# Cross attention on one Trainium2 core: other places in the tensor engine's order for first-pass pairs, turned maxima and output product

## The chip, the core and the metric

The kernel runs on one core of one Trainium2 chip. The metric is the device time of one execution in microseconds. It is a whole two-layer network (cross attention, self attention, feed-forward and expert blocks); the change touches only the cross attention, which is called twice, once in each layer.

## The reference, cut to what matters

Each layer begins with attention of 2 x 256 queries over 2 x 4096 context rows, with 16 heads of width 16:

```
scores = einsum('bqhd,bkhd->bhqk', q, k) / sqrt(16)   (+ mask, or + a bias linear in q - k in layer 1)
probs  = softmax(scores, axis=-1)
out    = einsum('bhqk,bkhd->bqhd', probs, v)
```

So there are 32 units of work per layer (2 batches x 16 heads), each of 256 queries x 4096 keys. The kernel calls such a unit a head, numbers it g = 0 to 31, and so does this text.

## The kernel before

Every engine has its own in-order program, written out by hand; semaphores connect them. `cross_attention` has one program for the tensor engine (TensorE, PE in the profile), ScalarE (ACT), VectorE (DVE), GpSimd (POOL) and the DMA queue.

**First pass** (`pass1`, L1172). For each head the exact maximum of every query's scores is found first. The 2 x 4096 scores of 128 queries are cut in N1 = 8 units u. A unit is one pair of matmuls, 128 queries x 1024 keys; the two matmuls have 64 rows each and run beside each other in the array. The pairs write `ps1`, which has two buffers (u % 2). VectorE takes the maximum of a unit (`take_max`, L1339), after the eighth the greatest of all (`greatest`, L1343, into `cwhole`). Pair u waits until `mx` is at least 8g + u - 1: the maximum of pair u - 2, the last user of its buffer, must be done.

**Turned maxima** (`turn_c`, L1185). GpSimd splits the maxima in three bf16 parts with four small chained operations (`c_rows`, L1098 to L1101). The tensor engine turns them (two transposes), ScalarE copies them into three rows of the query stack `qst` (`copy_c`, L1295). From then on the second pass yields scores less their maximum. The turn for head g + 1 stands in head g.

**Second pass** (`pass2`, L1204), 16 steps u = 0 to 15 per head. A step is two matmuls of 128 keys x 256 queries into one of three slots of `ps2`. ScalarE takes the exponential of the step (L1303, 512 columns) into `probs`. The semaphore `probs_ready` counts these, `c_ready` the copied maxima.

**Output** (`pv_group`, L1218). Four groups of eight fp32 products per head, 32 columns of the array each, accumulate `ps_o` (16 matmul records per group). ScalarE copies it to `o_sb` (`copy_o`, L1291). The **output product** (`finish` of the tensor engine, L1228, four records) sums the four partial outputs and turns them, and ScalarE copies the result to `raw` (L1309). VectorE divides later.

**Slots.** The turned maxima and the output product need room in `ps2`. At step TURN_AT = 7 the output product goes into half of one slot and the turned maxima into another. The tensor engine waits for both copies at steps 9 (`raw_ready`) and 10 (`c_ready`).

**Order.** `head` writes the tensor engine's order out. Let S be a second-pass step, P0 to P7 the first-pass pairs, V a group of the output, F the output product, T the turned maxima. A head in the middle (g = 1 to 29) runs, before the change:

```
S0 P6 P7 S1 S2 V S3 S4 S5 P0 P1 S6 V P2 S7 F T P3 S8 S9 S10 V S11 P4 P5 S12 S13 S14 V S15
```

P6 and P7 belong to head g + 1, P0 to P5 to head g + 2 (NEXT = 6: six pairs are run two heads ahead). The first V belongs to head g - 1, as does F. The lists that fix this are LAST_SUMS_AT, SUMS_AT, PASS1_AT, NEXT_AT, and FIRST_NEXT_AT for head 0. Heads 0, 30 and 31 have parts of it. The other engines follow the same order by the same constants: VectorE takes maxima NEXT to 7 of head g + 1, then the greatest, then maxima 0 to NEXT - 1 of head g + 2.

Of the kernel before, what the change touches and what calls it, by code (L numbers as in the profile page):

```python
# [297 lines left out]
N1 = QT * NC1  # L298
# [1 line left out]
TAIL = (NC1 - 1) * W1  # L300
CONSTANT_ROWS_AT = (8, 10, 12, 13)
KEY_CUTS = (0, 3, 5, 7, 9)
NEXT = 6


def unit_of(u):
# [664 lines left out]
def cross_attention(pr, buffers, weight=None, loading=None, scratch=None):  # L971
# [5 lines left out]
    NG = B * H  # L977
    N2 = KT // 2
    GROUP = 4
    NPV = N2 // GROUP  # L980

    TURN_AT, FIRST_TURN_AT = 7, 14
    SCORES2 = tuple((u + 2 * (u > TURN_AT)) % 3 for u in range(N2))
    FIRST_SCORES2 = tuple((u + 2 * (u > FIRST_TURN_AT)) % 3 for u in range(N2))
    F_SLOT, C_SLOT, FIRST_C_SLOT = (TURN_AT + 1) % 3, (TURN_AT + 2) % 3, (FIRST_TURN_AT + 2) % 3
    C_STEPS = 4
    NK = 16 * len(KEY_ROWS)
    kst, qall, vall, k_in = buffers.kst, buffers.qall, buffers.vall, buffers.k_in
# [2 lines left out]
    with ExitStack() as st:  # L991
# [15 lines left out]
        sc2, probs_ready, pv, o_copied, o_turned, raw_ready, o_done = (pr.sem(st, n) for n in (  # L1007
            "scores2", "probs_ready", "pv_done", "o_copied", "o_turned", "raw_ready", "o_done"))
# [26 lines left out]
        with nc.Block() as block:  # L1035
# [115 lines left out]
            def _(pe):  # L1151
# [24 lines left out]
                def turn_c(g, place=""):  # L1176

                    if place == "before":
                        pe.wait_ge(c_first, CHAIN)
                    else:  # L1180
                        pe.wait_ge(c_steps, C_STEPS * g)
                        pe.wait_ge(probs_ready, N2 * (g - 1) + (FIRST_TURN_AT if place == "first" else TURN_AT))
                    turned = ps_first_c if place == "first" else ps_c
                    for qt in range(QT):
                        mm = pe.transpose(turned[:, qt * P:(qt + 1) * P], cp[:, qt, :], pr.cb("identb"))  # L1185
                    mm.then_inc(c_turned, 1)

                def pass2(g, m, b, u, place):

                    first, last = place == "first", place == "last"  # L1190
                    scores = FIRST_SCORES2 if first else SCORES2
                    if u == 0:
                        pe.wait_ge(c_ready, g + 1)
                    if u == TURN_AT + 2 and not first:
                        pe.wait_ge(raw_ready, g)
                    elif u == TURN_AT + 3 and not first and not last:
                        pe.wait_ge(c_ready, g + 2)
                    elif u == (FIRST_TURN_AT if first else TURN_AT) + 1:
                        pe.wait_ge(probs_ready, N2 * g + u)
                    elif not (first and u < 3):  # L1200
                        pe.wait_ge(probs_ready, N2 * g + u - 2)
                    for x in range(2):
                        kt = 2 * u + x
                        mm = pe.matmul(ps2[:, scores[u], x, :], kst[:, m, kt * P:(kt + 1) * P], qst[:, m, :],  # L1204
                                       start=True, stop=True)
                    mm.then_inc(sc2, 1)
# [16 lines left out]
                def finish(g, b):  # L1223

                    pe.wait_ge(o_copied, g + 1)
                    pe.wait_ge(probs_ready, N2 * g + N2 + (TURN_AT - 1 if not (isinstance(g, int) and g == NG - 1) else 0))
                    for qt in range(QT):
                        mm = pe.matmul(ps_f[:, qt, :], o_sb[:, b, qt * P:(qt + 1) * P], pr.cf("sel4"),  # L1228
                                       start=True, stop=True)
                    mm.then_inc(o_turned, 1)  # L1230

                def head(g, h, m, b, place):


                    last, first = place == "last", place == "first"
                    nearest, second = not last, not last and place != "last but one"
                    for u in range(N2):
                        pass2(g, m, b, u, place)
                        if u == LAST_SUMS_AT and not first:
                            pv_group(g - 1, 1 - b, NPV - 1)  # L1240
                        if u in SUMS_AT:
                            pv_group(g, b, SUMS_AT.index(u), first)
                        if u == TURN_AT and not first:
                            finish(g - 1, 1 - b)
                        if u == (FIRST_TURN_AT if first else TURN_AT) and not last:
                            turn_c(g + 1, place)
                        if first and u < 6:
                            pass1(g + 1, (m + 1) % NBUF, u + 2)
                        if u == PASS1_AT and nearest and not first:
                            for i in range(NEXT, N1):  # L1250
                                pass1(g + 1, (m + 1) % NBUF, i)
                        for i in range(NEXT):
                            if u == (FIRST_NEXT_AT if first else NEXT_AT)[i] and second:
                                pass1(g + 2, (m + 2) % NBUF, i)

                LAST_SUMS_AT, SUMS_AT = 2, (6, 10, 14)
                PASS1_AT, NEXT_AT, FIRST_NEXT_AT = 0, (5, 5, 6, 7, 11, 11), (7, 8, 9, 11, 13, 15)
                if made_here:
                    pe.wait_ge(*loading)
                    for b in range(B):  # L1260
# [22 lines left out]
                all_heads(pe, head)  # L1283
                pv_group(NG - 1, 1, NPV - 1)
                finish(NG - 1, 1)

            @block.scalar
            def _(act):
                def copy_o(g, b):
                    act.wait_ge(pv, NPV * (g + 1))  # L1290
                    nc.scalar.copy(o_sb[:, b, :], ps_o).then_inc(o_copied, 1)  # L1291

                def copy_c(g, m, turned):
                    act.wait_ge(c_turned, g + 1)
                    nc.scalar.copy(qst[CROW:CROW + NPIECE, m, :], turned[0:NPIECE, :]).then_inc(c_ready, 1)  # L1295

                def head(g, h, m, b, place):
                    scores = FIRST_SCORES2 if place == "first" else SCORES2
                    for u in range(N2):
                        act.wait_ge(sc2, N2 * g + u + 1)  # L1300
                        if u % GROUP == 0 and not (place == "first" and u < SLOTS):
                            act.wait_ge(pv, NPV * g + u // GROUP - SLOTS // GROUP + 1)
                        nc.scalar.activation(probs[:, u % SLOTS, :, :], ps2[:, scores[u], :, :], ACT.Exp).then_inc(  # L1303
                            probs_ready, 1)
                        if u == COPY_AT and place != "first":
                            copy_o(g - 1, 1 - b)
                        if u == TURN_AT and place != "first":
                            act.wait_ge(o_turned, g)
                            nc.scalar.copy(raw[:, :, 1 - b, ds((h - 1 if b == 0 else h) * (DH + 1), DH + 1)],  # L1309
                                           ps_f[:, :, 0:DH + 1]).then_inc(raw_ready, 1)  # L1310
                        if u == (FIRST_TURN_AT if place == "first" else TURN_AT) and place != "last":
                            copy_c(g + 1, (m + 1) % NBUF, ps_first_c if place == "first" else ps_c)

                COPY_AT = 3
                if made_here:
                    for b in range(B):
                        act.wait_ge(q_direct, b + 1)
                        nc.scalar.activation(qfirst[:, b, :], ps2[:, b, 0, :], ACT.Identity, scale=0.25).then_inc(
                            qf_ready, 1)
                    for j in range(C):  # L1320
                        act.wait_ge(q_made, j + 1)
                        nc.scalar.activation(qwhole[:, j, :],
                                             (ps2[:, 2, :, :].rearrange("p x q -> p (x q)"), ps_o_whole)[j],
                                             ACT.Identity, scale=0.25).then_inc(q_read, 1)
                else:
                    for q in range(2 * C):
                        act.wait_ge(buffers.k_out[q], 16 * NB)
                copy_c(0, 0, ps_c)
                all_heads(act, head)
                copy_o(NG - 1, 1)  # L1330

            @block.vector
            def _(dve):
# [19 lines left out]
                def head(g, h, m, b, place):  # L1353

                    if place == "last":
                        return
                    for u in range(2 if place == "first" else NEXT, N1):
                        take_max(g + 1, 1 - b, u)
                    greatest(g + 1, 1 - b)
                    for u in range(NEXT if place != "last but one" else 0):  # L1360
                        take_max(g + 2, b, u)
# [1761 lines left out]
```

## Time and profile before

| | |
|---|---|
| median of 3 runs | 1620.11 us (1619.65 to 1620.88) |
| the profiled execution, device time | 1619.07 us |
| its span, first to last instruction | 1617.2 us |
| mean granted tensor-engine clock | 0.979 |
| busy: PE / DVE / ACT / POOL | 95% / 65% / 54% / 21% |
| cross attention of layer 0 | about 255 to 616 us of the span |
| cross attention of layer 1 | about 1070 to 1437 us of the span |

PE is the tensor engine's matmuls, PEld its weight loads, DVE VectorE, ACT ScalarE, POOL GpSimd. A busy PE is not PE at its peak: matmuls are pipelined and their ends are modelled, so start-to-start distances say more than durations. An "idle before" entry is the time that an engine stood idle ahead of the instruction, and what ended it.

### The profile page before, as it was taken

How to read it: one execution, taken by the hardware profiler on the slowest of the kernel's cores; microseconds unless marked ns; L12 is line 12 of the kernel's file. 1: busy time of each engine (PE TensorE's matmuls, PEld its weight loads, DVE VectorE, ACT ScalarE, POOL GpSimd, SP SyncE). 2: the span in 40 equal slices, each digit the busy share in tenths (PEclk: the TensorE clock that was granted, in tenths of full speed). 3: DMA queues.
4: the chain of work that ended last, by engine and by line, in shares of the span. 5: the costliest groups of instructions: out<-in, count | busy, mean ns of one | idle time of the engine just before them, and what ended most of it. 6: DMA issues, size and time to landing. Idle time of an engine off the chain costs nothing. (4 is left out here: it accounts for less than half of the span.)

```text
span 1617.2 us, 36725 instructions
## 1 busy us (share of the span) xinstructions
PE 1528.6 (95%) x12509; PEld 907.3 (56%) x12509; DVE 1057.9 (65%) x1619; ACT 874.3 (54%) x1910; POOL 339.9 (21%) x623
## 2 busy tenths in 40 slices
PE   9999998999999997998999999879999999989596
PEld 4444443444444444674758999724444444446396
DVE  6777788888888864748552111278888888826611
ACT  3222225888888884732632111238888888856232
POOL 1422221111111111020203444141111111100063
PEclk9999999999999999999989999989999999999798
DMA  6568762545545556200048999845455455303085
GB/s 214 179 207 234 217 184 79 95 83 82 92 81 85 92 95 175 45 1 1 2 165 269 323 314 316 261 84 95 84 82 92 77 88 88 53 2 106 14 243 136
DMA packets 158310, 207.45 MB, mean 128 GB/s; under 512 B 32135, under 2 KB 130433, under 8 KB 151157
## 3 DMA queue, kind: packets, MB, share of 16 engines
q1 hardware_dynamic: 149429, 199.99, 49.4%
q0 software_dynamic: 6720, 4.31, 1.6%
q10 hardware_dynamic: 2064, 1.87, 0.4%
q8 instruction: 61, 1.00, 0.3%
q14 instruction: 36, 0.29, 0.1%
HBM read 165.95 MB, written 41.39 MB: 128 GB/s over the span
## 5 line engine op out<-in xcount | busy, mean ns | idle before, releaser
L1339 DVE TENSOR_REDUCE top<-ps 128x1 f32<-128x1024 f32 x504 | 588.9, 1219 | 95.5 <-PE ps L1172 95.3
L1303 ACT ACTIVATE probs<-ps 128x512 f32<-128x512 f32 x1024 | 557.6, 601 | 133.3 <-PE ps L1204 122.8
L1204 PE MATMUL ps<-qst,kst 128*128 128x256 bf16 x2048 | 318.5, 277 | 4.9 <-ACT probs L1303 3.5
L1218 PE MATMUL ps_o<-probs,vst 128*32 128x256 f32 x4096 | 275.0, 386 | 1.4 <-ACT probs L1303 1.4
L1204 PEld LDWEIGHTS ps<-qst,kst 128*128 128x128 bf16 x2048 | 158.2, 98 | 207.3 <-ACT probs L1303 162.2
L1172 PE MATMUL ps<-kst,qst 64*128 64x512 bf16 (+1 forms) x520 | 172.3, 390 | 9.3 <-DVE top L1339 5.5
L1218 PEld LDWEIGHTS ps_o<-probs,vst 128*32 128x32 f32 x4096 | 107.0, 109 | 99.9 <-issue 41.1
L1172 PE MATMUL ps<-kst,q1st 64*128 64x512 bf16 x488 | 161.2, 387 | 0.0
L402 POOL COPY vst<-vall 128x512 f32 (+1 forms) x64 | 39.1, 611 | 556.5 <-PE ps_o L1218 553.4
L2438 PE MATMUL ps_h<-xe,vall 128*128 128x80 f32 x1024 | 149.7, 265 | 0.0
L2438 PEld LDWEIGHTS ps_h<-xe,vall 128*128 128x128 f32 x1024 | 136.4, 191 | 0.1
L712 ACT COPY vall<-ps_v 128x256 f32 (+1 forms) x64 | 23.9, 373 | 179.5 <-PE ps_v L615 179.5
L2655 DVE TENSOR_TENSOR hT<-silu,ps_h 128x320 f32<-128x320 f32 x32 | 15.6, 488 | 140.1 <-ACT silu L2534 140.1
L2454 PE MATMUL acc<-vall,hT 128*80 128x128 f32 x512 | 97.3, 274 | 1.0 <-DVE hT L2655 1.0
L750 POOL TENSOR_TENSOR vall<-vall,L_xattn_cv_b 128x256 f32<-128x256 f32 (+1 forms) x64 | 52.4, 821 | 181.4 <-ACT square_weights L714 169.8
L2534 ACT ACTIVATE silu<-ps_h 128x320 f32<-128x320 f32 x32 | 14.0, 437 | 138.3 <-PE ps_h L2438 138.3
L1172 PEld LDWEIGHTS ps<-kst,qst 64*128 64x128 bf16 (+1 forms) x520 | 35.8, 94 | 90.8 <-DVE top L1339 61.0
L812 DVE TENSOR_SCALAR probs<-ps_k,kbias 128x512 bf16<-128x512 f32 x64 | 48.0, 749 | 47.3 <-PE ps_k L605 46.8
L2342 POOL DMA_INDIRECT expert_rows_out<-ye,token x30 | 45.9, 1532 | 78.3 <-ACT ye L2547 75.8
L605 PE MATMUL ps_k<-other_x,wk 128*128 128x512 f32 x128 | 60.3, 593 | 0.9 <-ACT other_x L705 0.9
L605 PE MATMUL ps_k<-probs,wk 128*128 128x512 f32 x128 | 60.2, 592 | 0.0
L615 PE MATMUL ps_v<-wv,probs 128*128 128x512 f32 x128 | 60.1, 592 | 0.0
(454 smaller groups left out, 2098.5 us busy)
## 6 DMA issues: line engine op xcount, KB each, us to landing
kst<-kd SPq DMA_DIRECT2D x372, 128.0 KB
kd<-probs SPq DMA_DIRECT2D x64, 384.0 KB, 3.1
vall<-in_L_ffn_wg_dram SPq DMA_DIRECT2D x32, 512.0 KB, 6.2
vall<-in_L_ffn_wu_dram SPq DMA_DIRECT2D x32, 512.0 KB, 8.1
vall<-in_L_ffn_wd_dram SPq DMA_DIRECT2D x32, 512.0 KB, 6.1
w<-in_L_ffn_w_dram SPq DMA_DIRECT2D x16, 1024.0 KB, 7.2
vd<-square_weights SPq DMA_DIRECT2D x16, 512.0 KB, 4.1
vall<-vd SPq DMA_DIRECT2D x16, 512.0 KB, 6.9
```

The costliest lines, as they stand in the source:

```text
L605: mm = pe.matmul(ps_k[:, q % 2, :], wk[:, c, q // C, (q % C) * P:(q % C + 1) * P], ctxT[par][:, c, :], start=(c == 0), stop=(c == C - 1))
L615: mm = pe.matmul(ps_v[:, t % 2, :], ctxT[par][:, c, t * P:(t + 1) * P], wv[:, c, :, :].rearrange("p l d -> p (l d)"), start=(c == 0), stop ...
L750: g.tensor_tensor(v, v, pr.row["L0_xattn_cv_b"][:, :], ALU.add).then_inc(v_bias, 1)
L812: link(v.tensor_scalar(kp[:, q, 0, :], ps_k[:, q % 2, :], b, None, ALU.add))
L1172: mm = pe.matmul(ps1[:, u % 2, x * 512:(x + 1) * 512], queries[rows, m, qt * P:(qt + 1) * P], kst[rows, m, c * W1 + x * 512:c * W1 + (x + ...
L1204: mm = pe.matmul(ps2[:, scores[u], x, :], kst[:, m, kt * P:(kt + 1) * P], qst[:, m, :], start=True, stop=True)
L1218: mm = pe.matmul(ps_o[32 * j:32 * j + 32, :], vst[:, b, kt, :], probs[:, (kt // 2) % SLOTS, kt % 2, :], start=(kt < 4), stop=(kt >= KT - 4 ...
L1303: nc.scalar.activation(probs[:, u % SLOTS, :, :], ps2[:, scores[u], :, :], ACT.Exp).then_inc(probs_ready, 1)
L1339: v.tensor_reduce(top[:, b, qt, c:c + 1], ps1[:, u % 2, :], AX, ALU.max).then_inc(mx, 1)
L2342: nc.gpsimd.indirect_dma_start(yrows[e % 2], bass.IndirectOffsetOnAxis(token[:, e:e + 1], 0), ye[:, e % YB, :], None, bounds_check=N - 1, ...
L2438: mm = pe.matmul(hview[:, b, i, f, :], wgu[:, slot(e), i, c, f * P:(f + 1) * P], xe[:, b, c, :], start=(c == 0), stop=(c == C - 1))
L2454: mm = pe.matmul(ps_y[0:CAP0, b, half * P:(half + 1) * P], hT[:, b, f, :], wd[:, slot(e), f, half * P:(half + 1) * P], start=(f == 0), sto ...
```

## The change

- NEXT is 4 in place of 6: P4 to P7 belong to head g + 1, only P0 to P3 to head g + 2.
- T stands at step 10 in place of 7; F stands alone at step 15, after the last S. ScalarE's copies move with them.
- The pairs stand at other steps: P4 and P5 at 0, P6 at 3, P7 at 6, P0 at 7, P1 at 10, P2 and P3 both at 11. The V of the head before moves from step 2 to step 3.
- The slots and the waits follow: two slots alternate for steps 11 and 12, step 13 waits for `c_ready`, step 2 of the next head for `raw_ready`. F waits until the exponential of step 14 is done.

A head in the middle now runs:

```
S0 P4 P5 S1 S2 S3 V P6 S4 S5 S6 V P7 S7 P0 S8 S9 S10 V T P1 S11 P2 P3 S12 S13 S14 V S15 F
```

```diff
-NEXT = 6
+NEXT = 4
...
-    TURN_AT, FIRST_TURN_AT = 7, 14
-    SCORES2 = tuple((u + 2 * (u > TURN_AT)) % 3 for u in range(N2))
-    FIRST_SCORES2 = tuple((u + 2 * (u > FIRST_TURN_AT)) % 3 for u in range(N2))
-    F_SLOT, C_SLOT, FIRST_C_SLOT = (TURN_AT + 1) % 3, (TURN_AT + 2) % 3, (FIRST_TURN_AT + 2) % 3
+    TURN_AT, FIRST_TURN_AT = 10, 14
+    SCORES2 = tuple((u + (u > TURN_AT)) % 3 for u in range(N2))
+    FIRST_SCORES2 = tuple((u + (u > FIRST_TURN_AT)) % 3 for u in range(N2))
+    F_SLOT, C_SLOT, FIRST_C_SLOT = (N2 + 1) % 3, (TURN_AT + 1) % 3, (FIRST_TURN_AT + 1) % 3
...
-                        pe.wait_ge(probs_ready, N2 * (g - 1) + (FIRST_TURN_AT if place == "first" else TURN_AT))
+                        pe.wait_ge(probs_ready, N2 * (g - 1) + (FIRST_TURN_AT if place == "first" else TURN_AT) - 1)
...
-                    if u == TURN_AT + 2 and not first:
-                        pe.wait_ge(raw_ready, g)
-                    elif u == TURN_AT + 3 and not first and not last:
+                    turn_at = FIRST_TURN_AT if first else TURN_AT
+                    if u == 2 and not first and not (isinstance(g, int) and g == 1):
+                        pe.wait_ge(raw_ready, g - 1)
+                    elif u == turn_at + 3 and not last:
                         pe.wait_ge(c_ready, g + 2)
-                    elif u == (FIRST_TURN_AT if first else TURN_AT) + 1:
-                        pe.wait_ge(probs_ready, N2 * g + u)
+                    elif turn_at < u < turn_at + 3:
+                        pe.wait_ge(probs_ready, N2 * g + u - 1)
                     elif not (first and u < 3):
-                        pe.wait_ge(probs_ready, N2 * g + u - 2)
+                        pe.wait_ge(probs_ready, N2 * g + u - (1 if u < 2 else 2))
...
                     pe.wait_ge(o_copied, g + 1)
-                    pe.wait_ge(probs_ready, N2 * g + N2 + (TURN_AT - 1 if not (isinstance(g, int) and g == NG - 1) else 0))
+                    if isinstance(g, int) and g == NG - 1:
+                        pe.wait_ge(raw_ready, NG - 1)
+                    else:
+                        pe.wait_ge(probs_ready, N2 * g + 2 * N2 - 1)
...
-                        if u == TURN_AT and not first:
+                        if u == N2 - 1 and not first:
                             finish(g - 1, 1 - b)
...
-                        if u == PASS1_AT and nearest and not first:
-                            for i in range(NEXT, N1):
+                        for i in range(NEXT, N1):
+                            if u == PASS1_AT[i - NEXT] and nearest and not first:
                                 pass1(g + 1, (m + 1) % NBUF, i)
...
-                LAST_SUMS_AT, SUMS_AT = 2, (6, 10, 14)
-                PASS1_AT, NEXT_AT, FIRST_NEXT_AT = 0, (5, 5, 6, 7, 11, 11), (7, 8, 9, 11, 13, 15)
+                LAST_SUMS_AT, SUMS_AT = 3, (6, 10, 14)
+                PASS1_AT, NEXT_AT, FIRST_NEXT_AT = (0, 0, 3, 6), (7, 10, 11, 11), (9, 11, 13, 15)
...
-                        if u == TURN_AT and place != "first":
+                        if u == N2 - 1 and place != "first":
                             act.wait_ge(o_turned, g)
```

## Rows read from the trace of the kernel before

**Rows 1.** The page's costliest groups: count, busy us, mean ns, idle before.

```profile
L1339 DVE TENSOR_REDUCE top<-ps 128x1 f32<-128x1024 f32 x504 | 588.9, 1219 | 95.5 <-PE ps L1172 95.3
L1303 ACT ACTIVATE probs<-ps 128x512 f32<-128x512 f32 x1024 | 557.6, 601 | 133.3 <-PE ps L1204 122.8
```

**Rows 2.** Busy time in windows: PE, PEld, DVE, ACT, POOL, clock, DMA share, GB/s.

```profile
1160.00:1400.00 240.00, 240.00 (x2546) 114.21 (x2544) 206.68 (x206) 198.66 (x411) 37.65 (x132) 1.00 0.52 86
...
1160.18:1171.29 11.11, 11.11 (x119) 5.28 (x120) 9.49 (x10) 9.22 (x20) 1.73 (x7) 1.00 0.48 87
...
605.00:614.00 9.00, 7.51 (x86) 3.90 (x86) 0.00 (x0) 7.46 (x16) 0.00 (x0) 1.00 0.01 3
...
1076.00:1086.00 10.00, 6.39 (x42) 1.65 (x34) 4.39 (x5) 2.39 (x4) 2.07 (x7) 0.69 0.38 89
```

**Rows 3.** Groups of one middle head, 1160.18 to 1171.29 us: count, busy, mean, idle.

```profile
L1204 PE MATMUL ps<-qst,kst 128*128 128x256 bf16 x33 | 5.2, 275 | 0.0
L1218 PE MATMUL ps_o<-probs,vst 128*32 128x256 f32 x64 | 4.3, 385 | 0.0
```

**Rows 4.** Timeline of PE in a middle head: start, length, line, record count.

```profile
1151.26 0.39 PE L1204 MATMUL ps<-qst,kst 128*128 128x256 bf16 x2
1151.48 0.56 PE L1228 MATMUL ps<-consts,o_sb 128*128 128x64 f32 x4
1151.88 0.27 PE L1185 MATMUL ps<-constsb,cp 128*128 128x128 bf16 x2
1152.09 0.39 PE L1172 MATMUL ps<-kst,qst 64*128 64x512 bf16 x1
...
1152.41 0.83 PE L1204 MATMUL ps<-qst,kst 128*128 128x256 bf16 x6
1153.17 1.07 PE L1218 MATMUL ps_o<-probs,vst 128*32 128x256 f32 x16
1154.17 0.39 PE L1204 MATMUL ps<-qst,kst 128*128 128x256 bf16 x2
1154.49 0.39 PE L1172 MATMUL ps<-kst,qst 64*128 64x512 bf16 x1
...
1154.72 0.38 PE L1172 MATMUL ps<-kst,qst 64*128 64x512 bf16 x1
...
1155.03 0.83 PE L1204 MATMUL ps<-qst,kst 128*128 128x256 bf16 x6
```

**Rows 5.** Timeline across the end of head 0, layer 0.

```profile
267.57 1.07 PE L1218 MATMUL ps_o<-probs,vst 128*32 128x256 f32 x16
...
268.58 0.29 PE L1185 MATMUL ps<-constsb,cp 128*128 128x128 bf16 x2
...
269.01 0.39 PE L1172 MATMUL ps<-kst,qst 64*128 64x512 bf16 x1
...
269.45 2.35 DVE L1339 TENSOR_REDUCE top<-ps 128x1 f32<-128x1024 f32 x2 [0.60 <-PE ps L1172]
...
269.66 0.39 PE L1172 MATMUL ps<-kst,qst 64*128 64x512 bf16 x1
...
270.73 0.39 PE L1172 MATMUL ps<-kst,qst 64*128 64x512 bf16 x1 [0.68 <-DVE top L1339]
```

**Rows 6.** Timeline from the last maxima to their split parts, head 30.

```profile
593.40 2.36 DVE L1339 TENSOR_REDUCE top<-ps 128x1 f32<-128x1024 f32 x2 [0.49 <-PE ps L1172]
...
595.79 0.16 DVE L1343 TENSOR_REDUCE cwhole<-top 128x2 f32<-128x8 f32 x1
...
596.04 0.20 POOL L1098 TENSOR_TENSOR cp<-cwhole,nought 128x2 bf16<-128x2 f32 x1
...
596.88 0.20 POOL L1101 TENSOR_TENSOR cp<-crest,cp 128x2 bf16<-128x2 f32 x1
```

**Rows 7.** Timeline of ACT: three exponentials back to back, and those from step 12.

```profile
1149.48 1.59 ACT L1303 ACTIVATE probs<-ps 128x512 f32<-128x512 f32 x3
...
1155.54 3.85 ACT L1303 ACTIVATE probs<-ps 128x512 f32<-128x512 f32 x7 [0.34 <-PE ps L1204]
```

## Prediction

> **What bounds the kernel now.** I read the windows first, because the whole change lies in two stages that repeat one pattern. From 1160 to 1400 us the tensor engine is busy for all of 240.00 us, VectorE for 86%, ScalarE for 83%, at a granted clock of 1.00 [rows 2]. One head takes 11.11 us. A busy PE can hide waits, so I checked in two ways. The groups of one head show no idle time ahead of any matmul [rows 3], while VectorE and ScalarE stood idle waiting for the matmuls, in both cross attentions together 95.3 us and 122.8 us [rows 1]. And the timeline gives the distance from one start to the next for each kind of neighbour. These repeat to within 0.01 us wherever I looked in the middle heads:
>
> S to S 0.22 (S to S to S to V, 0.76, is two of them and 0.31 into V); S to P 0.32; P to P 0.23; P to S 0.32 after one pair and 0.31 after two; V to the next 1.00; S to F 0.22; F to T 0.40; T to P 0.21 [rows 4].
>
> A head before has 8 S-S, 3 S-P, 3 P-P, 5 P-S, 4 S-V, 4 steps out of V, one each of S-F, F-T, T-P: 1.78 + 0.95 + 0.68 + 1.58 + 1.25 + 4.01 + 0.23 + 0.39 + 0.21 = 11.08, against 11.11 measured. The array's own steps fill the head. So nothing waits that this change could free: it can only gain by a cheaper sequence of steps, and it loses by every wait that is longer than the steps around it.
>
> **The steps of the new order.** Work is the same: 16 S, 8 P, 4 V, F, T. The neighbours change: one P-P (0.23) becomes a P-S (0.32), since there are six runs of pairs in place of five. That is +0.09 us per head. V to T replaces V to S; head 0 shows V to T at 1.01 (267.57 to 268.58) [rows 5], so it costs nothing. F to T (0.40) becomes F to S, which no row shows. Its ends are 0.22, the step of F's own neighbour S to F, and 0.56, F's whole length [rows 4]; I take 0.39, as F's four passes come ahead of either successor. Sum of the steps: 11.2 us. If nothing waits, that is the head.
>
> **First wait: P3 for the maximum of P1.** `ps1` has two buffers, so P3 may start only when VectorE has finished with P1. The precedent is in rows 5. The pair at 269.01 is followed by S, by the pair at 269.66, and by one directly behind it that would have started at 269.89. It started at 270.73, idle until VectorE's maximum ended: 0.44 from the pair to the maximum, 1.22 for the maximum (mean 1219 ns [rows 1]), 0.06 from its end to the next pair, 1.72 in all. In the new order T, P1, S11, P2, P3 stand so in every middle head: P1 to P3 is P-S + S-P + P-P = 0.32 + 0.32 + 0.23 = 0.87 of steps against 1.72. VectorE is free for P1 when it comes, as the maximum of P0 was taken while T waited. The pause is 0.85 us. Everything on the tensor engine is queued behind P3 (S12 and on), and ScalarE behind that. In the order before, a V lies between P0 and P2 (0.23 + 0.31 + 0.32 + 1.00 = 1.86) and a V, F and T between P1 and P3, so both keep 1.72 without a pause.
>
> **Second wait: T for the split maxima.** T of head g + 1 needs P7, its maximum, the greatest, and four GpSimd operations. Step by step: P7 to its maximum 0.44 [rows 5], maximum 1.22 [rows 1], greatest 0.03 behind (593.40 + 2.36 to 595.79), GpSimd 0.25 after the start of that, 1.04 from its first to the end of its last operation (596.04 to 597.08) [rows 6], release 0.06 as for P3: 3.04 us. Before, P7 stood at step 0 and T at step 7, some 5.4 us later. Now P7 stands at step 6 and T at step 10. Between them: P7-S7 0.32, S7-P0 0.32, P0-S8 0.32, two S-S 0.44, S10-V 0.31, V-T 1.00 = 2.71 us. T pauses 0.33 us. GpSimd's copies of V and of the queries, which stand ahead of this in its queue, need the V at step 3 and have over 3 us, so they hide. Behind the waiting T are P1 and S11; ScalarE's `copy_c` comes 0.3 us later, well before S13 wants it.
>
> **Third wait: F for the exponential of step 14.** Counted from S12: its exponential starts 0.51 later (1155.03 to 1155.54), the next two follow at 0.49 (1.59 for three, less one of 0.60, halved) and take 0.60 [rows 1, 4, 7]. With the release: 0.51 + 0.98 + 0.60 + 0.06 = 2.15. F comes at 0.76 + 1.00 + 0.22 = 1.98 of steps. It pauses 0.17 us, taken as 0.15. The V at step 14 needs only the exponential of step 11, S0 of the next head needs the same step 14 that F has already waited for, and S2 needs the copy behind F, for which S0, P4, P5 and S1 leave over 1.4 us: nothing more there.
>
> **Do other waits take over?** P5 needs the maximum of P3. From P3: 0.31 + 0.22 + 0.22 + 0.31 + 1.00 + 0.22 + 0.15 + 0.39 + 0.32 + 0.23 = 3.4 us, while VectorE, which must first finish P2's, needs at most 2.6. P6 and P7 have a V ahead of each. VectorE's sum per head is as before, 9.5 us [rows 2], less than the head. S11 and S12 wait for exponentials 9 and 10, done while V and T run. The DMAs and GpSimd's copies are paced by the heads and get slower with them. None binds.
>
> **The sum.** Per middle head +0.09 + 0.85 + 0.33 + 0.15 = +1.42, from which I take 0.02 for the rounding of the starts: +1.40, a head of 12.5 us. The waits do not hide each other: each is counted from an event that the one before has already delayed. There are 29 middle heads (1 to 29) in each of two layers: 58 x 1.40 = +81.2. The ends: head 0 has two pairs fewer (each 0.32 + 0.32 - 0.22 = 0.42), head 30 two more, partly in time that ScalarE sets, and in head 31 F no longer stands amid steps. I take -1 us per layer, between -2 and +1. Total +79 us. The profiled execution's span of 1617.2 would become 1696, its own 1619.07 us then 1698; the median of the runs is 1.0 above that. **Forecast: 1699 us, 4.9% slower.**
>
> **Rivals.**
>
> *The clock falls.* The tensor engine now stands still some 1.3 us in 12.5. Where it had stood still for long, from 1076 to 1086 us with 6.39 us of work in 10.00, the granted clock was 0.69, partly its lower level of 1.2 GHz [rows 2]. Against it: 605 to 614 us, PE busy 7.51 of 9.00 (83%), clock 1.00, in the same rows; the new head is busier (89%), with pauses of 0.85 at most. At 1.2 GHz the steps alone, 11.2 us, would approach twice that, so one head in ten at half clock adds some 8 us x 6 = +48: 1747 us. Chance 5%. The Trainium skill, "TensorE: Matmul & The Clock Gate", section "HAM oscillation — how this bites in real kernels", tells of this: gaps for which the engine waits can bring the array back to half rate each time round a loop. By the row above that does not happen at this density.
>
> *Only the later waits bind.* If VectorE reached P1's maximum early enough, or P3's pause lay in time lost anyway, 0.09 + 0.33 + 0.15 = 0.57 remain: 58 x 0.57 = +33, 1653 us. For it speaks only that one row shows the precedent; against it that all its terms are on the path. 5%.
>
> *No wait binds.* Then +0.09 x 58 = +5: 1625 us, slower by 0.3%. It needs 0.85 us less in a chain of three measured terms. 4%.
>
> *Faster.* The place is F. If F followed by S costs 0.22, not 0.39, the steps alone come to 11.03, less than 11.11: 58 x -0.08 = -5 us, 1615 us. It decides only if P3's pause is under 0.08 us and T's and F's vanish, that is, if the chain from P1 to P3 takes under 0.95 where 1.72 was seen. 3%. If those pauses stay while F is cheap, it is the forecast less 10 us, and inside its range. A further 2% I leave for no difference, for instance a release that the rows hide.
>
> The forecast has 81%. In its own range, F to S at 0.22 (-10) and no pause at F (-9) give 1680, and F to S at 0.56 (+10) with the ends at +1 (+4) gives 1713. The likeliest case thus lies in 1680 to 1713. To leave no more than 2 in 10 out, with the clock's case touched at its low end, I give 1672 to 1718. A measurement of this kernel can tell a difference of about 0.2%. **Chances:** faster 0.03, same 0.02, slower 0.95.
>
> **What the changed kernel's profile would show.** The head at 12.5 us. P3 idle some 0.85 us with VectorE's maximum as its releaser, in each of 58 heads; before T, 0.3 us with GpSimd as releaser; before F, 0.15 us with ScalarE. The steps S-P, P-S and V-any unchanged, clock 1.00. VectorE and ScalarE less busy by share, the other stages as before. The prediction is wrong if the pair behind P2 starts 0.23 later without idle time, if T starts 1.00 behind V, or if a wait that I call hidden (P5, S11, S13, S2) shows up.

## The result and the profile after

The changed kernel takes 1708.39 us (median; 1702.7 to 1709.5), against 1620.49 us for the kernel before in the same series: 1.054 times as long, 95% interval 1.052 to 1.056. The forecast was 1699 us within 1672 to 1718. The profiled execution took 1709.5 us and its span is 1707.6 us, against 1617.2 us before: 90.4 us more. From the copy of the first turned maxima to the last read of the output product, the cross attention of layer 0 lasts 406.8 us (256.5 to 663.3) in place of 362.2 (253.9 to 616.1), that of layer 1 411.5 (1116.4 to 1527.9) in place of 368.6 (1067.6 to 1436.2). So 87.5 of the 90.4 us lie there.

The two groups of the page that answer to [rows 1] (count, busy us, mean ns, idle before):

```profile
L1343 DVE TENSOR_REDUCE top<-ps 128x1 f32<-128x1024 f32 x504 | 597.4, 1221 | 184.0 <-PE ps L1172 183.4
L1307 ACT ACTIVATE probs<-ps 128x512 f32<-128x512 f32 x1024 | 555.0, 597 | 173.5 <-PE ps L1205 160.0
L1172 PE MATMUL ps<-kst,qst 64*128 64x512 bf16 (+1 forms) x519 | 190.8, 392 | 48.1 <-DVE top L1343 44.9
```

The maximum and the exponential are no slower than before; both engines stand idle longer for the tensor engine, and a wait for VectorE has appeared ahead of the first-pass pairs: 44.9 us, where before the same group showed 5.5. The windows that answer to [rows 2] (PE, PEld, DVE, ACT, POOL, clock, DMA share, GB/s):

```profile
1160.00:1400.00 240.00, 221.66 (x2234) 100.65 (x2226) 182.24 (x178) 180.18 (x360) 33.30 (x114) 1.00 0.44 75
```

The tensor engine is busy 92% where it was busy 100%, at the same granted clock of 1.00. 2234 matmul records fit in 240 us where 2546 did. That is a head of 12.7 us for one of 11.11.

The timeline of a middle head of layer 1, which answers to [rows 4] to [rows 6]: P6 was earlier, the first pair here is P7 (1255.16), then P0 (1255.80), T (1258.26), P1 (1258.47), P2 (1259.12), P3 (1260.19), S15 (1262.27), F (1262.64), S0 (1263.14).

```profile
1255.16 0.39 PE L1172 MATMUL ps<-kst,qst 64*128 64x512 bf16 x1
...
1255.59 1.22 DVE L1343 TENSOR_REDUCE top<-ps 128x1 f32<-128x1024 f32 x1 [0.86 <-PE ps L1172]
...
1256.85 0.16 DVE L1347 TENSOR_REDUCE cwhole<-top 128x2 f32<-128x8 f32 x1
...
1256.88 1.07 PE L1219 MATMUL ps_o<-probs,vst 128*32 128x256 f32 x16
...
1257.09 0.20 POOL L1098 TENSOR_TENSOR cp<-cwhole,nought 128x2 bf16<-128x2 f32 x1 [2.74 <-DVE cwhole L1347]
...
1257.92 0.20 POOL L1101 TENSOR_TENSOR cp<-crest,cp 128x2 bf16<-128x2 f32 x1
...
1258.26 0.28 PE L1185 MATMUL ps<-constsb,cp 128*128 128x128 bf16 x2 [0.30 <-ACT probs L1307]
...
1258.47 0.39 PE L1172 MATMUL ps<-kst,qst 64*128 64x512 bf16 x1
...
1258.91 3.49 DVE L1343 TENSOR_REDUCE top<-ps 128x1 f32<-128x1024 f32 x3 [0.71 <-PE ps L1172]
...
1259.12 0.39 PE L1172 MATMUL ps<-kst,qst 64*128 64x512 bf16 x1
...
1260.19 0.39 PE L1172 MATMUL ps<-kst,qst 64*128 64x512 bf16 x1 [0.68 <-DVE top L1343]
...
1262.27 0.39 PE L1205 MATMUL ps<-qst,kst 128*128 128x256 bf16 x2
...
1262.64 0.66 PE L1232 MATMUL ps<-consts,o_sb 128*128 128x64 f32 x4
...
1263.14 0.38 PE L1205 MATMUL ps<-qst,kst 128*128 128x256 bf16 x2
```

What to see there, as distances from one start to the next:

- P2 to P3 is 1.07 us in place of 0.23. P1 to P3 is 1.72, made of 0.44 to the maximum, 1.22 for it and 0.06. Pause: 0.84.
- V to T is 1.38 in place of 1.00. The chain is P7 to its maximum 0.43, maximum 1.22, greatest 0.04 behind, GpSimd 0.24 later, 1.03 for its four operations, and 0.14 from their end (1258.12) to T. Pause: 0.38.
- S15 to F is 0.37 in place of 0.23. Pause: 0.14.
- F to S0 is 0.50, the step that no row of before had.

The next S15 and F stand at 1274.95 and 1275.32, so this head is 12.68 us long. Heads 4 to 27 of a layer are a hardware loop of six turns with four heads each; heads 0 to 3 and 28 to 31 are written out ahead of it and behind it. In the loop, the first head of each turn but the first (five in a layer) is 12.86 to 12.91 us long. Heads 2, 3 and 29, outside it, are 12.59 us long, and there V to T is 1.30, F to S 0.47, and the profile names GpSimd as what T waits for. Head 2 of layer 0:

```profile
291.67 0.20 POOL L1101 TENSOR_TENSOR cp<-crest,cp 128x2 bf16<-128x2 f32 x1
291.93 0.28 PE L1185 MATMUL ps<-constsb,cp 128*128 128x128 bf16 x2 [0.23 <-POOL cp L1101]
```

### The profile page after: what moved, and what is told of

It is laid out like the page before. It is cut to its first block and busy times, and to the rows that moved or that the text cites. A ratio compares the mean times of both kernels' runs of the same rounds, so it can differ in the third digit from the quotient of the medians.

```text
span 1707.6 us, 36723 instructions
## 1 busy us (share of the span) xinstructions
PE 1562.4 (91%) x12495; PEld 910.0 (53%) x12509; DVE 1063.7 (62%) x1619; ACT 892.0 (52%) x1910; POOL 340.1 (20%) x623
## 5 line engine op out<-in xcount | busy, mean ns | idle before, releaser
L1343 DVE TENSOR_REDUCE top<-ps 128x1 f32<-128x1024 f32 x504 | 597.4, 1221 | 184.0 <-PE ps L1172 183.4
L1172 PE MATMUL ps<-kst,qst 64*128 64x512 bf16 (+1 forms) x519 | 190.8, 392 | 48.1 <-DVE top L1343 44.9
L1172 PE MATMUL ps<-kst,q1st 64*128 64x512 bf16 x488 | 180.0, 388 | 0.0
L1172 PEld LDWEIGHTS ps<-kst,qst 64*128 64x128 bf16 (+1 forms) x520 | 43.3, 94 | 168.7 <-DVE top L1343 93.3
```

The lines of the kernel that those rows point to most:

```text
L1172: mm = pe.matmul(ps1[:, u % 2, x * 512:(x + 1) * 512], queries[rows, m, qt * P:(qt + 1) * P], kst[rows, m, c * W1 + x * 512:c * W1 + (x + ...
L1343: v.tensor_reduce(top[:, b, qt, c:c + 1], ps1[:, u % 2, :], AX, ALU.max).then_inc(mx, 1)
```

## Experiments

The theory, called A in the expectations: the tensor engine's order has three chains that are longer than the steps between their ends, each chain makes a pause of its own, and nothing else of the change costs more than a few us. The rivals: the pauses share one lost time, so that removing one only moves it; T waits for something else than its maxima; or the new positions of T and F cost by themselves. All ratios are to the kernel before, with 95% intervals.

**F waits one exponential less.**

```diff
-                        pe.wait_ge(probs_ready, N2 * g + 2 * N2 - 1)
+                        pe.wait_ge(probs_ready, N2 * g + 2 * N2 - 2)
```

> The changed kernel, with the output product waiting for the exponential of step 13 (the last user of its slot) in place of step 14. Theory A (the wait costs its pause and also lays bare the first weight load of the product: in the changed kernel's trace F pauses 0.14 us and its step to S0 is 0.50 where 0.39 was seen from F to T before): 58 heads x (0.14 + 0.11) = 14 us less than the changed kernel's 1708 us, so 1694, and F to S at 0.39. Theory B (0.50 is the price of F ahead of S itself): 58 x 0.14 = 8 us less, 1700, F to S stays at 0.50. Theory C (F's releaser is something else): 1708.

Measured: 1691.43 us, ratio 1.046 (1.044 to 1.048), where the change has 1.054. The difference of the ratios, 0.0082, is 13 us; theory A said 14, theory B 8. The head lasts 12.44 us in place of 12.69. Timeline of S15, F's weight loads, F and S0:

```profile
1197.74 0.39 PE L1205 MATMUL ps<-qst,kst 128*128 128x256 bf16 x2
1197.87 0.53 PEld L1232 LDWEIGHTS ps<-consts,o_sb 128*128 128x128 f32 x4
1197.97 0.56 PE L1232 MATMUL ps<-consts,o_sb 128*128 128x64 f32 x4
1198.37 0.38 PE L1205 MATMUL ps<-qst,kst 128*128 128x256 bf16 x2
```

S15 to F is 0.23, F to S0 is 0.40. The pause is gone, and 0.10 of the 0.50 with it, so that part was no price of F ahead of S. Here F's first fp32 weight load (PEld) starts at 1197.87, while S15 still runs and 0.10 before F's first product. In the changed kernel it starts only when the wait ends, together with the product:

```profile
1262.64 0.52 PEld L1232 LDWEIGHTS ps<-consts,o_sb 128*128 128x128 f32 x4 [0.26 <-ACT probs L1307]
```

F's four records last 0.66 us together there, here 0.56, as before the change. This is what theory A said.

**P3 alone, later.**

```diff
-... NEXT_AT ... = ..., (7, 10, 11, 11), ...
+... NEXT_AT ... = ..., (7, 10, 11, 14), ...
```

> The changed kernel with pair P3 behind the V of step 14 in place of directly behind P2; nothing else moved. Theory A (each pause is one chain of its own, and P3's is P1's maximum): the pause of 0.84 goes; one more run of pairs costs 0.09; P5 of the next head now comes 0.32 + 0.23 + 0.39 + 0.32 + 0.23 = 1.49 us behind P3 where 1.72 are needed, so it pauses 0.22; F comes later and loses its pause and bare load (0.25). Sum -0.78 per head, 57 heads: -44, so 1664 us, T's pause as before. Theory B (the pauses pass the same lost time around, VectorE or ScalarE being late anyhow): the time goes to T's or S's wait and the kernel stays over 1695.

Measured: 1663.16 us, ratio 1.029 (1.027 to 1.031). P3, the maxima, and then F, S0, P4, P5:

```profile
1202.29 0.39 PE L1172 MATMUL ps<-kst,qst 64*128 64x512 bf16 x1
...
1202.72 3.62 DVE L1343 TENSOR_REDUCE top<-ps 128x1 f32<-128x1024 f32 x3 [0.37 <-PE ps L1172]
1202.84 0.56 PE L1232 MATMUL ps<-consts,o_sb 128*128 128x64 f32 x4
1203.23 0.38 PE L1205 MATMUL ps<-qst,kst 128*128 128x256 bf16 x2
1203.54 0.39 PE L1172 MATMUL ps<-kst,qst 64*128 64x512 bf16 x1
...
1204.00 0.39 PE L1172 MATMUL ps<-kst,qst 64*128 64x512 bf16 x1
```

P3 starts directly behind its V. P5 comes 0.46 behind P4 in place of 0.23, again 1.71 behind the pair (P3) whose maximum it needs. F does not pause. The head is 11.93 us, 0.76 less (12.04 at the turns of the loop); the pause at T stayed. The time was not passed around.

**P7 alone, sooner.**

```diff
-... PASS1_AT ... = (0, 0, 3, 6), ...
+... PASS1_AT ... = (0, 0, 3, 5), ...
```

> The changed kernel with pair P7 one step sooner (behind S5, before S6 and the V of step 6, in place of behind that V); nothing else moved. Theory A (T waits for the chain P7, maximum, greatest, four GpSimd operations): P7 stands 1.5 us further from T, the pause of 0.37 goes; P7 alone between two S costs 0.09 more than behind a V. -0.28 x 58 = -16, so 1692 us. P3's pause stays 0.84. Theory B (T waits for ScalarE's exponential or for GpSimd being busy with its copies of V and the queries): nothing gained, 1708 + 5 = 1713.

Measured: 1694.48 us, ratio 1.047 (1.045 to 1.049), 11 us less than the change by the ratios. 16 were expected. The head bears them out: it is 12.42 us, 0.27 shorter, and 58 x 0.27 = 16; the times of the whole network, with intervals of some 3 us each, give them only within their noise. Timeline from the split to T, P1, P2 and P3:

```profile
1208.21 0.20 POOL L1101 TENSOR_TENSOR cp<-crest,cp 128x2 bf16<-128x2 f32 x1
1208.23 1.07 PE L1219 MATMUL ps_o<-probs,vst 128*32 128x256 f32 x16
1209.23 0.28 PE L1185 MATMUL ps<-constsb,cp 128*128 128x128 bf16 x2
1209.45 0.39 PE L1172 MATMUL ps<-kst,qst 64*128 64x512 bf16 x1
...
1210.10 0.39 PE L1172 MATMUL ps<-kst,qst 64*128 64x512 bf16 x1
...
1211.16 0.39 PE L1172 MATMUL ps<-kst,qst 64*128 64x512 bf16 x1 [0.68 <-DVE top L1343]
```

T follows V at 1.00. So its wait was for the split maxima, though the profile of the change names ScalarE's `probs` as the releaser: T waits for two semaphores, one after the other, and the exponential of the second (step 8) had ended 1.0 us before T started. The exponential that ended 0.05 before T there was step 10's, and in this run T starts 0.3 us before that one ends. P3's pause is as it was.

**All three taken away by placing alone.**

```diff
-... PASS1_AT, NEXT_AT ... = (0, 0, 3, 6), (7, 10, 11, 11), ...
+... PASS1_AT, NEXT_AT ... = (0, 0, 3, 4), (7, 7, 11, 11), ...
...
-                        pe.wait_ge(probs_ready, N2 * g + 2 * N2 - 1)
+                        pe.wait_ge(probs_ready, N2 * g + 2 * N2 - 2)
```

> The changed kernel with all three pauses taken away by placing alone: pairs P4 to P7 at steps 0, 0, 3, 4, P0 to P3 at 7, 7, 11, 11, and F waiting for step 13's exponential. T at step 10, F behind the last S, NEXT = 4 and the slots stay as in the change. Theory A (all of the loss is in the three pauses, their bare loads and one more run): five runs as before the change, no pause, a head of 11.1 us, 1616 to 1620 us, that is the time before the change. Theory B (the new positions of T and F, or four pairs two heads ahead, cost by themselves): some of the 88 us stays, over 1630.

Measured: 1617.80 us, ratio 1.000 (0.998 to 1.002).

```profile
1160.00:1400.00 240.00, 239.96 (x2542) 113.51 (x2546) 207.33 (x205) 202.70 (x411) 37.61 (x127) 1.00 0.49 83
```

The whole loss is gone with T at step 10, F last and four pairs two heads ahead, as in the change. The positions of T and F cost nothing by themselves. In the loop one head in four is still 11.29 to 11.34 us long, the others 11.11. In the long one ScalarE goes round its loop, and the exponential of step 0 comes late:

```profile
1206.49 0.19 ACT L1313 COPY raw<-ps 128x34 f32 x1
1207.00 2.07 ACT L1307 ACTIVATE probs<-ps 128x512 f32<-128x512 f32 x4 [0.32 <-issue]
```

In another head of the same kernel the copy stands at 1217.80 and the exponential at 1218.01, 0.21 behind. S3 waits for it, as the changed order has no V between S2 and S3 any more.

**The pattern moved into the kernel before.** T, F, slots and waits of the kernel before, only its pairs moved:

```diff
-... NEXT_AT ... = ..., (5, 5, 6, 7, 11, 11), ...
+... NEXT_AT ... = ..., (5, 7, 8, 8, 11, 11), ...
```

> The kernel before, with T, F, slots and waits untouched, but its pairs at steps 5, 7, 8, 8, 11, 11 in place of 5, 5, 6, 7, 11, 11, so that T, P1, S8, P2, P3 stand as T, P1, S11, P2, P3 do in the change. Theory A (that pattern alone makes the pause of P3): 0.84 us pause plus 0.1 for other neighbours in 58 heads: +54 to +60, so 1675 to 1680 us. Theory B (the pause needs the change's late T or its four pairs ahead): no pause, 1620 to 1626.

Measured: 1679.71 us, ratio 1.039 (1.037 to 1.041), 61 us more than before by the medians and 63 by the ratio, at the upper end of what theory A said.

```profile
1199.40 3.49 DVE L1339 TENSOR_REDUCE top<-ps 128x1 f32<-128x1024 f32 x3 [1.25 <-PE ps L1172]
...
1200.68 0.39 PE L1172 MATMUL ps<-kst,qst 64*128 64x512 bf16 x1 [0.68 <-DVE top L1339]
```

The pause of P3 stands there with the same idle entry of 0.68. Every head has 12.07 us, one in four 12.50, since VectorE's division of the finished heads holds up one more pair. The four letters P1, S, P2, P3 make this part of the loss, whatever else the change does.

**One more run of pairs.** The kernel before, `NEXT_AT` = (5, 5, 6, 7, 11, 12).

> The kernel before, with P5 one step later (P4, S12, P5 in place of P4, P5, S12): one more run of pairs, no chain shortened below 1.72 us. It measures the disputed cost of a switch between pairs and second-pass steps alone: S-P + P-S less P-P and S-S, 0.32 + 0.32 - 0.23 - 0.23 = 0.18 us per head, 58 heads: +10.5, so 1631 us. If the steps of the timeline are an artefact of modelled ends and the array has slack, the time stays at 1620.

Measured: 1632.02 us, ratio 1.009 (1.008 to 1.011), 12 to 18 us more. Every head lasts 11.32 us in the trace, 0.21 more, with no idle time ahead of any matmul from 1120 to 1400 us: 58 x 0.21 = 12 us. The step between a pair and a second-pass step is a real cost of the array. It is this, and not a wait, that fills the head before.

**Fewer runs of pairs.** The kernel before with four runs, `NEXT_AT` = (5, 5, 7, 7, 12, 12):

> The kernel before, with its pairs at steps 5, 5, 7, 7, 12, 12: P2 and P3 together behind T, so four runs of pairs in place of five, and no pair nearer than 1.72 us to the maximum it needs. If the tensor engine's steps are the bound: -0.09 us per head, 58 heads: -5, so 1615 us (0.3% faster than before). If spacing leaves a small pause at P5 or P7, 1620 or a little over.

Measured: 1617.93 us, ratio 0.999 (0.998 to 1.000): of the 5 us expected, 1 to 2 came, and the interval just reaches no difference. Three heads in four last 11.01 us, as expected, the fourth 11.37: there VectorE's division stands between two maxima, and P5 starts 0.58 behind P4.

```profile
1230.16 1.23 DVE L1339 TENSOR_REDUCE top<-ps 128x1 f32<-128x1024 f32 x1 [0.34 <-PE ps L1172]
...
1231.30 0.19 DVE L1349 RECIPROCAL rcp<-raw 128x8 f32 x1
1231.66 0.29 DVE L1351 TENSOR_TENSOR attn<-raw,rcp 128x128 f32 x1 [0.17 <-DVE rcp L1349]
1231.88 3.48 DVE L1339 TENSOR_REDUCE top<-ps 128x1 f32<-128x1024 f32 x3
...
1232.57 0.39 PE L1172 MATMUL ps<-kst,qst 64*128 64x512 bf16 x1
...
1233.15 0.39 PE L1172 MATMUL ps<-kst,qst 64*128 64x512 bf16 x1 [0.19 <-DVE top L1339]
```

The same kernel with the division after the last of these maxima (`u == 2` becomes `u == NEXT - 1` in VectorE's `head`):

> The kernel before with pairs at 5, 5, 7, 7, 12, 12 (four runs) and VectorE's division after the maximum of P5 in place of P2. With the division behind P2, one head in four lasted 11.37 us in place of 11.01, with a pair waiting 0.35 us for VectorE. Theory: that pause goes, 58 x 0.36/4 = 5 us less than without the edit (1618), so 1613 us. If the pair waits for something else: 1618.

Measured: 1614.98 us, ratio 0.997 (0.995 to 0.998). The heads from 2 to 29 all last 11.01 us: the pause was the division's.

**The changed order with four spaced runs.** P4 to P7 at (0, 0, 4, 4), P0 to P3 at (8, 8, 12, 12), F waiting for step 13:

> The changed kernel with P4 to P7 at steps 0, 0, 4, 4, P0 to P3 at 8, 8, 12, 12, F waiting for step 13's exponential: T at 10 and F last as in the change, four runs of pairs, all spaced. If only pauses and runs count: a head of 11.03 us in place of 11.11, 1613 to 1616 us, faster than the kernel before by 0.3 to 0.4%. If the positions of T and F cost something by themselves, it is slower than the kernel before with four runs.

Measured: 1613.43 us, ratio 0.996 (0.995 to 0.997). Its heads last 11.01 us and, every other head of the loop by turns, 11.18 to 11.24 and 11.20, with 0.17 at S3 in one and 0.18 at P5 in the other. Both were then taken away:

```diff
-                LAST_SUMS_AT, SUMS_AT = 3, (6, 10, 14)
+                LAST_SUMS_AT, SUMS_AT = 2, (6, 10, 14)
...
-                        if u == 2 and m == 1 and not (isinstance(g, int) and g < NBUF):
+                        if u == NEXT - 1 and m == 1 and not (isinstance(g, int) and g < NBUF):
```

> The changed kernel with four spaced runs (P4 to P7 at 0, 0, 4, 4, P0 to P3 at 8, 8, 12, 12, F waiting for step 13's exponential), and two small pauses taken away that the traces of such kernels show once in four heads each: the V of the head before moves from behind S3 back to behind S2, so that S3 no longer waits for the exponential of step 0 (0.17 us, in the head where ScalarE goes round its loop), and VectorE's division of a finished head comes after the maximum of P3 in place of before it, so that P5 does not wait for that maximum (0.17 us). Theory: 58 heads x 0.34/4 = 5 us less than the same kernel without these two edits (1613), so 1608 us, a head of 11.01 us throughout. If the pauses only move to another pair or step: 1613.

Measured: 1610.61 us, ratio 0.994 (0.993 to 0.996): 9 us faster than the kernel before. Every head from 2 to 29 lasts 11.01 us, so both pauses are gone and did not move. Of the 5 us that they were to give, the ratios of the two kernels (0.9960 and 0.9944) show 3, and their intervals overlap: that the last edit made the whole faster is shown by the heads, not by the times.

```profile
1160.00:1400.00 240.00, 240.00 (x2574) 116.64 (x2572) 211.10 (x209) 201.76 (x416) 38.41 (x131) 1.00 0.49 82
```

2574 records in place of the 2546 of [rows 2] in the same 240 us, the tensor engine busy for all of it.

## Why the prediction was right, point by point

**The bound.** Right. The order before left the tensor engine no idle time but 0.04 us in one head of four (P0 to P1 is 0.26 there, which the prediction did not see), and the split run showed that its steps are the array's own: 0.2 us of steps more per head came out as 0.2 us of head.

**P3.** Forecast 0.85 us, measured 0.84 in each middle head. Its release is 0.06 us, as taken, in and outside the loop. The precedent at the end of head 0 [rows 5] was the whole proof; the run with the pattern in the kernel before bears it out.

**T.** Forecast 0.33, measured 0.30 in the heads outside the loop and 0.38 in it. The chain was right. Outside the loop the release is 0.06, as taken from P3, and the profile names GpSimd, as forecast; in the loop the release is 0.14, the term that was short, and the profile names ScalarE.

**F.** The pause was forecast at 0.15 and is 0.14. The step F to S was taken at 0.39 within 0.22 to 0.56 and is 0.50. This is the term of the sum that was mis-sized most, by 0.11 us x 58 = 6 us. The first run above shows why: the pause has a second price, the first weight load of F, which otherwise runs beside S15. Without the pause the step is 0.39 to 0.40, as taken; the reason given for 0.39, four passes ahead of either successor, was not tested.

**Waits that I called hidden.** S3 was not in the list and does wait, by some 0.1 us in the first head of a turn, and F to S0 takes another 0.08 to 0.10 there, both where the engines go round their loops. That is 0.2 us in ten heads: 2 us. P5, S11, S13 and S2 did not wait.

**The sum.** Forecast head 12.5 us, measured 12.69 (12.59 outside the loop, 12.86 to 12.91 at its turns). The two traces tell where the difference lies. The spans differ by 90.4 us where +79 was forecast. Heads 1 to 29 of both layers take 91.2 us more, where 81.2 was forecast: 6 us of the 10 are F's, 2 the turns of the loop, 2 T's. Heads 0, 30 and 31 take 1.4 us less in layer 0 and 2.3 less in layer 1, where 1 less each was forecast; layer 1 lies just outside the -2 to +1 that was given. The other 2.9 us lie outside the cross attention, where the kernels do the same. So the forecast was 9 us low because two terms of the sum were too small (F to S, and T's release in the loop) and one was left out (the turns of the loop); the ends erred by less than 2 us the other way.

**The rivals.** The clock stayed at 1.00 in the stage, with the tensor engine 92% busy by the windows. P3's pause lay on the path. And the rival on the faster side named F ahead of S as its place, at 0.22; with all pauses gone F to S is 0.39, and the changed order is as fast as the one before and no faster. So F had nothing to give.

## What to carry to other kernels

When an engine with a hand-written order is busy all the time, write down the start-to-start step of each kind of neighbour and the length of each chain through other engines. A new order can then be priced by adding up: its steps, and for each chain the part by which it is longer than the steps between its ends. Here two pairs placed side by side, 0.87 us behind the one whose buffer they need when 1.72 is wanted, cost 49 of the 88 us, and the same work with no pair nearer than 1.72 us to the one whose buffer it needs, and with the pairs in fewer runs, is faster than both kernels (by 0.6% than the one before).

## What I had not expected of the hardware

- A pause lays bare work that is else hidden. F's pause of 0.14 us cost another 0.10, as its fp32 weights were not loaded ahead (four records in 0.66 us in place of 0.56).
- The release of a wait is not one figure. For P3, from the end of the maximum, it is 0.06 us everywhere. For T, from the end of GpSimd's last operation, it is 0.14 us in the hardware loop and 0.06 in the heads written out, where the awaited values are constants. For F it is the other way round: from the end of the exponential to the first product 0.05 us in the loop, and 0.14 outside. P3's awaited value too is worked out in a register in the loop, so register work alone does not explain this. T and F wait for two semaphores, P3 for one; no run separates the two, and the cause stays open.
- A turn of the hardware loop costs nothing where the other engines have work in hand (11.01 us in every head of the last run), and 0.2 us where the next step waits for ScalarE's first exponential (0.51 from the copy to the exponential in place of 0.21).
- A change between 64-row pairs and 128-row steps costs the array 0.09 to 0.1 us each way. One run less was worth 0.10 us per head (11.01 for 11.11). The Trainium skill, "TensorEngine Tiling (Array Packing)", section "Key Properties", says that a change of the tiling mode drains the engine. The steps of the traces agree with that in so far as each change has a price (S to S 0.22, S to P 0.32); whether the price is a drain no run here separates.
